# Expert steps written out, a ring of four token tiles, paired first maxima, and a first expert split by ScalarE and VectorE

### What is the reference?

```python
def attn(x, W_attn, W_out, b_out):          # 16 query heads of 16, 4 key/value heads, values of 64
    q, k, v = split(x @ W_attn)
    q, k = apply_rope(q), apply_rope(k)
    probs = softmax(einsum('bkgqd,bkld->bkgql', q, k) / 16 ** 0.5)
    return einsum('bkgql,bkle->bkgqe', probs, v).reshape(B, L, 1024) @ W_out + b_out

def ffn(x, gate_w, base_gate_up, base_down, expert_gate_up, expert_down):
    base_y = silu_mul(x @ base_gate_up) @ base_down        # 256 -> 2 * 512 -> 256
    w, idx = top_k(softmax(x @ gate_w), 2)                 # 8 experts, 2 of them per token
    comb = zeros(n, 8).at[..., idx].add(w / w.sum())
    out = sum(comb[:, e:e+1] * (silu_mul(x @ expert_gate_up[e]) @ expert_down[e]) for e in range(8))
    return out + base_y

xn = layernorm(x)                                          # x is 2 x 1024 x 256, fp32
return x + attn(xn, ...) + ffn(xn, ...)
```

### Which lines change?

The loops over expert tiles on every engine are written out; the buffer of incoming token rows has four places in place of two, and the store of a result tile follows one tile later in the queue of SyncE. In the tail, now the last 9 tiles, the first maxima's scores come as pairs of matmuls into two banks that are reduced in one instruction. For that, the up products of all tiles share one bank and the down products move to another. The first routed expert's weights are split in three parts by ScalarE (high) and VectorE (low) during base tiles 9 to 12, and GpSimd splits the others. x arrives in five pieces, the first of two tiles in place of four. The evictions and waits at the start of the base tiles are put in another order.

```diff
-TAIL = 14
+TAIL = 9
+XR = 4
+        X_PARTS = [(0, 2), (2, 4), (4, 8), (8, 12), (12, 16)]
-        xt_in = sb("xt_in", [P, 2, D])
-        fb = xt_in
+        fb = sb("fb", [P, 2, D])
+        xt_in = r_gt[:, 0:XR * D].rearrange("p (r d) -> p r d", r=XR)
...
+        ps_cm = ctx.enter_context(nc.psum_tensor("ps_cm", [P, 2 * 512], F32))
+        bank = [t[:, c * 512:(c + 1) * 512] for t in (ps_s, ps_f[0], ps_f[1], ps_cm) for c in range(2)]
+        ps_gate, ps_up, ps_y = (bank[1], bank[3]), bank[2], bank[4][:, 0:D]
...
+        W0 = 9
+        def expert_part(e, q):
+            o = e % RING * 2 * WS + q * (WS // 3)
+            return ring[:, o:o + WS // 3], ring[:, o + WS:o + WS + WS // 3], big[:, o + WS:o + WS + WS // 3]
-        fills = [[(v, j) for j in range(16)] for v in range(2)]
+        fills = [[(v, kt) for kt in range(8)] for v in range(2)]
...
-            def load_x(n, h, first=False):
-                if not first:
-                    sp.wait_ge(f_xtp, n - 1)
+            def load_x(n):
+                if n >= NT + XR:
+                    sp.wait_ge(f_xtp, n - XR + 1)
...
                 sp.wait_ge(w_split, split_by)
-                sp.dma_start(xt_in[:, h, :], xd[ds(n * P, P), :]).then_inc(f_xl[h], 16)
+                sp.dma_start(xt_in[:, n % XR, :], xd[n * P:(n + 1) * P, :]).then_inc(f_xl[n % XR], 16)
...
-            def move_xy(steps, n0):
-                with sp.Fori(0, steps // 2) as i:
-                    for h in range(2):
-                        n = i * 2 + (n0 + h)
-                        load_x(n + 2, (n0 + h) % 2)
-                        store_y(n - 1, (n0 + h + 1) % 2)
+            def move_xy(n0, n1):
+                for n in range(n0, n1):
+                    load_x(n + XR)
+                    store_y(n - 2, n % 2)
...
-            for e in range(RING):
+            pool.wait_ge(w_first_lo, 3)
+            pool.sem_inc(w_split, 1)
+            for e in range(1, RING):
                 split(e)
...
+                if t == NT - 1:
+                    ev_xT(0, 0)
                 if t:
                     a_qk_out(t - 1, 1 - t % 2)
...
-            n0 = 5
-            with act.Fori(0, (NF - TAIL - n0) // 2) as i:
-                for h in range(2):
-                    act_step(i * 2 + (n0 + h), 1 - h)
+            for n in range(5, NT):
+                act_step(n, n % 2)
+                if W0 <= n < W0 + 3:
+                    hi, _, raw = expert_part(0, n - W0)
+                    act.wait_ge(s_wexp[0], 32)
+                    nc.scalar.activation(hi, raw, ACT.Copy).then_inc(w_first_hi, 1)
+            for n in range(NT, NF - TAIL):
+                act_step(n, n % 2)
...
-            dve.wait_ge(a_lo, 2 * NT)
             low_xT(0, 0)
...
+                if W0 < n <= W0 + 3:
+                    hi, lo, raw = expert_part(0, n - W0 - 1)
+                    dve.wait_ge(w_first_hi, n - W0)
+                    V.tensor_tensor(lo, raw, hi.bitcast(F32), ALU.subtract).then_inc(w_first_lo, 1)
...
-            def reduce_one(v, j):
-                dve.wait_ge(t_p1, 16 * v + j + 1)
-                V.tensor_reduce(mpart[:, v % 2, j:j + 1], ps_misc, AX.X, ALU.max).then_inc(t_red, 1)
+            def reduce_first(v, kt):
+                dve.wait_ge(t_p1, 16 * v + 2 * kt + 2)
+                qt, kc = kt // 2, kt % 2
+                V.tensor_reduce(mpart[:, v % 2, 4 * qt:4 * qt + 4].rearrange("p (e k) -> p e k", k=2)[:, :, kc],
+                                ps_cm[:, :].rearrange("p (e k) -> p e k", e=2), AX.X, ALU.max).then_inc(t_red, 2)
...
             x_T(0, 0, None)
+            pe.wait_ge(b_split, 3)
+            pe.wait_ge(a_ro, NT + 1)
+            up(0, 0, 0, BASE)
             pe.wait_ge(a_ro, NT + 2)
+            up(0, 0, 1, BASE)
             pe.wait_ge(a_vev, NT)
-            pe.wait_ge(b_split, 3)
-            up(0, 0, 0, BASE)
-            up(0, 0, 1, BASE)
...
-            with pe.Fori(0, (NF - TAIL - NT - 1) // 2) as i:
-                e0 = slot_of(i * 2 + 1)
-                e1 = step(i * 2 + (NT + 1), 1, i * 16 + 32,
-                          lambda: slot_of(i * 2), e0, lambda: slot_of(i * 2 + 2))
-                step(i * 2 + (NT + 2), 0, i * 16 + 32, lambda: e0, e1, lambda: slot_of(i * 2 + 3))
+            for n in range(NT + 1, NF - TAIL):
+                e2 = step(n, n % 2, 16 * ((n + 1 - NT) // XR + 1), lambda: e0, e1, lambda: slot_of(n + 1 - NT))
+                e0, e1 = e1, e2
...
-            def fill(v, j):
-                qt, e, kc = j // 4, j // 2 % 2, j % 2
-                mm(ps_misc, QTs[e * ST:(e + 1) * ST, v % 4, qt * P:(qt + 1) * P],
-                   KT[e * ST:(e + 1) * ST, v // 4 % 2, kc * 512:(kc + 1) * 512], start=True, stop=True).then_inc(t_p1, 1)
+            def fill(v, kt):
+                qt, kc = kt // 2, kt % 2
+                for e in range(2):
+                    mm(bank[6 + e], QTs[e * ST:(e + 1) * ST, v % 4, qt * P:(qt + 1) * P],
+                       KT[e * ST:(e + 1) * ST, v // 4 % 2, kc * 512:(kc + 1) * 512], start=True, stop=True).then_inc(t_p1, 1)
```

More of the change, by code:

```diff
@@ L175, in build @@
         ps_f = [ctx.enter_context(nc.psum_tensor(f"ps_f{e}", [P, 2 * 512], F32)) for e in range(2)]
-        ps = [ctx.enter_context(nc.psum_tensor(f"ps{i}", [P, 512], F32)) for i in range(6, 8)]
-        bank = [t[:, c * 512:(c + 1) * 512] for t in (ps_s, ps_f[0], ps_f[1]) for c in range(2)] + [p[:, :] for p in ps]
+        ps_cm = ctx.enter_context(nc.psum_tensor("ps_cm", [P, 2 * 512], F32))
+        bank = [t[:, c * 512:(c + 1) * 512] for t in (ps_s, ps_f[0], ps_f[1], ps_cm) for c in range(2)]
+        ps_gate, ps_up, ps_y = (bank[1], bank[3]), bank[2], bank[4][:, 0:D]
         ps_ctx, ps_misc = bank[6], bank[7]
@@ L182, in build @@
         s_wexp = [sem(f"w_expert_in{i}") for i in range(E)]
+        w_first_hi, w_first_lo = sem("w_first_expert_high"), sem("w_first_expert_low")
         w_free, w_hi, w_split, b_hi, b_split = sem("w_place_free"), sem("w_high_parts"), sem("w_expert_split"), sem("w_base_high"), sem("w_base_split")
@@ L185, in build @@
         r_tab, f_xtl, f_htl = sem("r_tables_ready"), sem("f_xT_low_ready"), sem("f_hT_low_ready")
-        s_x = [sem(f"x_in{i}") for i in range(4)]
+        s_x = [sem(f"x_in{i}") for i in range(len(X_PARTS))]
         s_mem, s_fill = sem("constants_set"), sem("row_padding_set")
@@ L197, in build @@
         s_disp = sem("rows_dispatched")
-        f_xl = [sem(f"f_x_loaded{i}") for i in range(2)]
+        f_xl = [sem(f"f_x_loaded{i}") for i in range(XR)]
         f_xtp, f_xt = sem("f_xT_in_psum"), sem("f_xT_ready")
@@ L271, in _ @@
             xv = x.rearrange("b (t p) d -> p (b t) d", p=P)
-            for j in range(4):
-                sp.dma_start(xs[:, 4 * j:4 * j + 4, :], xv[:, 4 * j:4 * j + 4, :]).then_inc(s_x[j], 16)
+            for j, (t0, t1) in enumerate(X_PARTS):
+                sp.dma_start(xs[:, t0:t1, :], xv[:, t0:t1, :]).then_inc(s_x[j], 16)
                 if j == 0:
@@ L295, in _ @@
                 sp.dma_start(kb[rows, :, :], row_out[:, t, NH:NHK, :].rearrange("p (c e) k -> p c (e k)", e=2)).then_inc(a_qst[t % 2], 16)
-            def load_x(n, h, first=False):
-                if not first:
-                    sp.wait_ge(f_xtp, n - 1)
-                k = n - NT
-                split_by = sp.value_load(eready[0:1, k:k + 1] if isinstance(k, int) else eready[0:1, ds(k, 1)],
-                                         min_val=1, max_val=E)
+            def load_x(n):
+                if n >= NT + XR:
+                    sp.wait_ge(f_xtp, n - XR + 1)
+                split_by = sp.value_load(eready[0:1, n - NT:n - NT + 1], min_val=1, max_val=E)
                 sp.wait_ge(w_split, split_by)
-                sp.dma_start(xt_in[:, h, :], xd[ds(n * P, P), :]).then_inc(f_xl[h], 16)
+                sp.dma_start(xt_in[:, n % XR, :], xd[n * P:(n + 1) * P, :]).then_inc(f_xl[n % XR], 16)
             def store_y(n, h):
                 sp.wait_ge(f_ye, n + 1)
-                if isinstance(n, int) and n < NT:
+                if n < NT:
                     sp.dma_start(yd[n * P:(n + 1) * P, :], y_base[:, n % YR, :]).then_inc(f_yb[n % YR], 16)
                 else:
-                    sp.dma_start(yd[ds(n * P, P), :], y_sb[:, h, :]).then_inc(f_ys[h], 16)
+                    sp.dma_start(yd[n * P:(n + 1) * P, :], y_sb[:, h, :]).then_inc(f_ys[h], 16)
             def load_expert(e):
@@ L331, in _ @@
             sp.wait_ge(r_tab, 3)
-            def move_xy(steps, n0):
-                with sp.Fori(0, steps // 2) as i:
-                    for h in range(2):
-                        n = i * 2 + (n0 + h)
-                        load_x(n + 2, (n0 + h) % 2)
-                        store_y(n - 1, (n0 + h + 1) % 2)
-            for h in range(2):
[L340 to L345, removed]
+            for n in range(NT, NT + XR):
+                load_x(n)
+            store_y(NT - 3, (NT - 3) % 2)
+            def move_xy(n0, n1):
+                for n in range(n0, n1):
```

(65 more changed lines are left out.)

6 lines of the change are left out of this document (3 added, 3 removed).

### What does the profiler show before the change?

One profiled execution on the slowest core, in us unless ns is written; L12 is line 12 of the kernel. 1 busy time (PEld: TensorE's weight loads), 2 busy tenths in 40 slices (PEclk: granted clock), 3 DMA queues, 4 the chain that ended last, 5 costly groups with the idle time before them and its releaser, 6 DMA issues.

```text
span 936.7 us, 15127 instructions
## 1 busy us (share of the span) xinstructions
PE 888.5 (95%) x4822; PEld 482.9 (52%) x4823; DVE 622.7 (66%) x982; ACT 440.4 (47%) x723; POOL 636.4 (68%) x370
## 2 busy tenths in 40 slices
PE   4967999999989999899999999999999999999998
PEld 3646788887768677533333333333333333332587
DVE  5866655455445676577778777777777777773675
ACT  2741223222223222366666666666666666667300
POOL 5920779444431000299999999999999999999700
PEclk9987999999999999999999999999999999999999
DMA  9997531133551112312221121212332423101472
GB/s 335 321 284 241 179 113 51 45 118 118 158 145 45 40 40 63 86 40 64 64 57 59 39 75 46 62 48 63 102 95 70 119 68 97 35 30 35 127 233 73
DMA packets 128909, 95.58 MB, mean 102 GB/s; under 512 B 33168, under 2 KB 119440, under 8 KB 128848
## 3 DMA queue, kind: packets, MB, share of 16 engines
q1 hardware_dynamic: 120464, 75.84, 27.6%
q0 software_dynamic: 4736, 14.68, 4.8%
q10 hardware_dynamic: 3648, 4.27, 1.3%
HBM read 55.05 MB, written 39.71 MB: 101 GB/s over the span
## 4 chain that ended last, share of the span: by engine, by line
PE 45%; POOL 28%; issue 18%; DVE 3%; DMA 2%; ACT 1%; SPq 1%; ACTq 0%; POOLq 0%; DVEq 0%
POOL big L540 14%; POOL big L545 14%; PE ps_f L1118 10%; PE ps L1139 9%; PE ps_s L1118 4%; PE ps L1263 4%; PE ps_f L1315 3%; PE ps_s L1315 3%; PE ps_f L1125 2%; DMA xt_in<-xd 2%; PE ps_s L1249 2%; PE ps_f L1081 2%; PE ps L1230 1%; PE ps_s L1100 1%; PE ps_s L1077 1%
## 5 line engine op out<-in xcount | busy, mean ns | idle before, releaser
L945 DVE TENSOR_REDUCE mpart<-ps_f 128x2 f32<-128x1024 f32 x240 | 288.2, 1211 | 109.2 <-PE ps_f L1240 102.6
L696 ACT ACTIVATE big<-ps_s 128x1024 f32<-128x1024 f32 x256 | 261.7, 1022 | 123.0 <-PE ps_s L1249 106.3
L540 POOL TENSOR_TENSOR big<-big 128x1024 f32<-128x1024 f32 x128 | 299.0, 2368 | 0.5
L1263 PE MATMUL ps<-big,mid 128*64 128x512 f32 x1024 | 276.2, 617 | 4.1 <-ACT r_eq L671 0.4
L545 POOL TENSOR_TENSOR big<-big 128x1024 f32<-128x1024 f32 x64 | 150.9, 2363 | 114.9 <-ACT big L696 114.8
L1249 PEld LDWEIGHTS ps_s<-QT_r,KT_r 64*128 64x128 f32 x512 | 47.6, 183 | 169.5 <-ACT big L696 149.4
L1249 PE MATMUL ps_s<-QT_r,KT_r 64*128 64x512 f32 x512 | 127.6, 495 | 2.1 <-ACT big L696 0.9
L1263 PEld LDWEIGHTS ps<-big,mid 128*64 128x64 f32 x1024 | 51.5, 134 | 97.4 <-issue 96.5
L1240 PE MATMUL ps_f<-KT_r,QT_r 64*128 64x512 f32 x480 | 95.1, 393 | 0.0
L1118 PE MATMUL ps_f<-big_r,xT_hi 128*128 x232 | 76.8, 412 | 0.0
L1139 PE MATMUL ps<-big_r,wrk_r 128*128 x312 | 62.3, 298 | 6.1 <-DVE w_in_r L797 2.3
(11 more groups left out here) (159 smaller groups left out, 1296.5 us busy)
## 6 DMA issues: line engine op xcount, KB each, us to landing
qd<-big SPq DMA_DIRECT2D x16, 512.0 KB, 4.1
mid<-qd SPq DMA_DIRECT2D x32, 256.0 KB, 3.0
cd<-big SPq DMA_DIRECT2D x32, 256.0 KB, 2.1
big<-cd SPq DMA_DIRECT2D x14, 512.0 KB, 5.4
xt_in<-xd SPq DMA_DIRECT2D x39, 128.0 KB, 2.1
yd<-wrk SPq DMA_DIRECT2D x39, 128.0 KB, 1.7
big<-L_ffn_expert_gate_up SPq DMA_DIRECT2D x4, 1024.0 KB, 6.3
big<-L_ffn_expert_gate_up POOLq DMA_DIRECT2D x4, 1024.0 KB, 6.4
```

The costliest lines, as they stand in the source:

```text
L540: nc.gpsimd.tensor_tensor(o, o, probs[:, kt, :, :], ALU.add).then_inc(t_add, 1)
L696: nc.scalar.activation(probs[:, kt, :, :], ps_s[:, :].rearrange("p (h q) -> p h q", h=2), ACT.Exp, scale=SCALE).then_inc(t_e, 1)
L945: V.tensor_reduce(mpart[:, v % 2, 4 * qt:4 * qt + 4].rearrange("p (e k) -> p e k", k=2)[:, :, kc], ps_f[kc][:, :].rearrange("p (e k) -> p ...
L1263: last = mm(ps_ctx[e * DV:(e + 1) * DV, :], v_nat[:, lu // 4 % 2, kt, :], probs[:, kt, e, :], start=kt == 0, stop=kt == 7)
```

### How long did it take before?

| | us |
|---|---|
| median of 3 runs | 939.62 (935.85 to 939.78) |
| the profiled execution's own time | 938.66 |
| its span | 936.7 |
| TensorE matmuls busy | 888.5 (95%) |
| VectorE busy | 622.7 (66%) |
| ScalarE busy | 440.4 (47%) |
| GpSimd busy | 636.4 (68%) |
| span up to the first base tile's matmul | 58.4 |
| start of attention, read from the trace | about 386 |
| start of the output projection | 877.4 |

### What did the forecast say?

TensorE was taken to set the pace in the 386 us before the attention, at 5.2 us a tile. Gains for start, ring, loops, tail and clock were summed to 11 us, forecasting 929 us, range 921 to 937.

### Faster or slower?

The kernel now needs 1.7% less time.

The kernel after takes 921.62 us (median of 4 runs, 921.26 to 922.28) against 938.16 us for the kernel before, over its runs on record so far (4 runs, 935.85 to 939.78; the first three are those of the table above): a ratio of 0.9829, 95% interval 0.981 to 0.9849, faster by 16.5 us. The profiled execution's own time is 921.54 us, its span 919.7 us.

The account below looks back on a forecast made before the run.

Parts of the forecast that it names:

- the attention only shifted: Attention and output projection, the other 550 us of the span: they keep their instructions and should only shift.
- the ring's term: Routed tiles between 212 and 264 us: four places for token rows hide about 4 us of TensorE's 4.9 us standing.
- Base tiles start earlier: Shared experts' first matmul, at 58.35 us after 4.90 us idle: starts about 2 us earlier with its eviction before two copies.
- half a microsecond from the smaller first piece of x: Start of the kernel: the smaller first piece of x may add half a microsecond to the gain.
- The low clock may shorten: Between 58 and 98 us, clock 0.74 then 0.82: the low clock may shorten with the earlier start, 1 us.
- Without loops: Tiles before the attention: a few tenths of 5.2 us may go in some of 25 tiles, 1.5 us, a guess.
- The tail: Last tiles before the attention: pairs need 21 insertions instead of 37, with the same matmuls; counted as 2 us.
- The feared way to 945 us: Tail reductions delay VectorE 1 to 2 us per tile, look-ahead stalls the queue: over 15 us more; slower given 0.06.

### Why was the prediction right, and where its sizes were off?

The main cause, stated outright: the kernel gained 17.0 us of span because TensorE, which sets the pace before the attention, gets through its part there sooner; 12.1 us of that are busy time (888.5 to 876.4 us) and 4.9 us standing still. The largest portion, 6.1 us, comes from putting the first-maximum matmuls in as pairs, 16 insertions into the stream of large matmuls in place of 32. With them put back to single matmuls alone, the kernel took 928.15 us in place of 921.62 us, and the tail took the 94.1 us it had taken before in place of 88.0. About 2.6 us of the 6.1 need the two matmuls of a pair to lie in different halves of TensorE's rows, where they run at the same time; with both in the same half the kernel took 924.02 us, and 3.5 us of the gain were left. The other portions are 5.1 us at the start and 5.9 us over the routed tiles.

The forecast was 929 us, some 10 us below the kernel before; the measured time lies 16.5 us below it and 0.6 us inside the range of 921 to 937. Direction and place were right (the attention only shifted by 17.0 us). The sizes were not: two terms were too high by about 2 us together and three too low by about 8 us (the whole gain of the routed tiles taken for the ring's term). That the time still fell into the range is luck in part, as errors of both signs met:

- **Base tiles start earlier: 2 us, plus half a microsecond from the smaller first piece of x.** TensorE's idle time before the first matmul of the base tiles did shrink by 2.8 us (4.90 to 2.10). The half microsecond had the wrong sign: VectorE takes the statistics of tiles 2 and 3 ahead of the scaling of tiles 0 and 1, had to wait 2.45 us for the second piece, and the first transpose came at 9.51 us in place of 8.65 (9.16 to 10.12 us in six further traces with the smaller piece). The first base matmul came 1.69 us earlier in all.
- **The low clock may shorten: 1 us.** Mis-sized: it was worth 3.4 us. Before, TensorE ran its first base tile at 0.50 of its clock behind 4.90 us of idle time; after, with 2.10 us, at 1.00. From its first base matmul to the copying out of the first tile's result 17.33 us became 13.96. That idle time is the cause was shown by keeping it long: with the old order of the start alone (927.42 us) the clock fell again, and with 28 useless transposes put into the gap (925.66 us) it did not, although the first base matmul was as late; from that matmul to the copying out it took 13.62 us with the transposes, 15.84 without. It is a tendency and not a certainty: in the trace with two places for token rows the clock fell behind an idle time of 2.10 us as well, and the same 4.90 us cost 1.9 us over after with the old order where they cost 3.4 us in before. Nor is the size a constant of the kernel before: of seven of its runs, the two with a mean granted clock of 0.995 took 936.56 and 936.68 us, the five with 0.987 or 0.989 took 939.55 to 940.86 us, and the trace read here had 0.989. (In a second series of seven the two were less tied: 938.61 us at 0.995, 938.38 us at 0.989.)
- **A ring of four hides rows that landed late: 4 us.** Right in direction, but the ring's own share was over-sized and the rest had causes that the term did not name. Tiles 17 to 39 (tiles 0 to 15 are the base expert's, the others the routed experts') gained 5.9 us, 4.4 us of it on a single tile. Before that tile, the queue of SyncE spent 5.82 us on issuing seven loads for the attention, the row load behind them let TensorE wait 2.73 us, and then the clock fell to about half. With two places for token rows and the seven loads together (923.86 us) that tile lost 2.4 us, with the clock intact, and the routed tiles kept 3.5 us of the gain: the ring itself was worth 2.4 us. With two places and the loads issued one per tile (922.83 us), no tile lost anything and the span was 919.9 us against 919.7 us. Rows that really landed late, 7.1 us after their issue and next to loads of expert weights, cost 0.3 and 0.4 us on tiles 27 and 31; with two places this went too, as the row load no longer stood behind the store of a result, or as the loops were written out, which no run separates. In the Trainium skill, the page DMA: Bandwidth & Descriptors, section Issuing engines are not separate DMA queues, says that the sequencer's time to start a DMA is usually small beside the transfer. The row load itself agrees with that: 0.36 us to issue, about 3 us from issue to landing. But the seven loads ahead of it took 0.4 to 1.8 us each to issue, and one after another they were what the slowest tile waited for.
- **Without loops: 1.5 us, a guess.** It was about 0.2 us from tile 16 to tile 26, the gain of after over these ten tiles; a routed tile takes 5.30 us before and 5.29 us after. In this stretch no row came late, so hardly any of a loop's cost showed in the time.
- **The tail: 2 us.** The term that was off by the most; it measured 6.1 us. The 17 us over 37 insertions that the forecast started from are 0.46 us each, and that measure was right: over 5.28 us a tile (3.74 for the last) the tail cost 16.5 us before for 37 insertions and 10.4 us after for 21, 0.44 and 0.49 us an insertion. What failed is the discount: as a pair has the same matmuls and its reduction takes 1.21 us on VectorE, only 2 us were counted. A single first-maximum matmul and a pair both take 0.49 us; with both matmuls of the pair in the same 64 rows it took 0.73 us. The reductions took 1.22 us, as foreseen, and a tile with three insertions took 6.8 us on average (6.33 to 7.12) in place of 6.64, in part for them (the pairs' weight loads waited 1.5 us for them in four places); but there were some seven such tiles in place of twelve.

The feared way to 945 us did not come about: no tile of the tail took more than 0.5 us over the 6.64 us of before, where 1 to 2 us were feared, and the queue of loads and stores, looking four tiles ahead, waited once for an expert's split, for 0.3 us.

The Trainium skill, in TensorE: Matmul & The Clock Gate, section Part 3: Packing small matmuls — row/col tiling, says that matmuls whose contraction is shorter than the array can be placed on different row groups and run concurrently there. The two traces agree: 0.49 us for a pair in different row groups, 0.73 us in the same.

The first expert's split by ScalarE and VectorE shows no effect of its own: before, TensorE did not wait at the first routed tiles either (the kernel after is 5.05 us ahead at the last base tile and at the first routed tile alike). It was not tried alone. Neither was the first piece of x; that it costs 0.9 us at the first transpose is read from the traces, and how much of it lasted to the first base matmul stays open.

### What carries over to other kernels?

A short stop of the engine that sets the pace is to be priced twice: its own length, and the clock that may fall behind it (2.73 us of waiting cost a tile 4.4 us with the clock lost, a wait of 2.55 us cost 2.4 us with the clock kept). Look at what else the queue has to issue ahead of a late load before making the buffer deeper: spreading seven issues over seven tiles did with two places what four places did (span 919.9 and 919.7 us). And when small matmuls are inserted into a stream of large ones, count insertions as well as matmuls (pairs saved 3.5 us in the same row group), and put matmuls of half the rows together so that they lie in different row groups (2.6 us more). The pairs here wrote to different banks in both cases; what one bank would do is not shown.

### What did the runs show of the hardware that was not expected?

- A single matmul of 64 rows and 512 columns took 0.49 us; two took 0.49 us together in different row groups and 0.73 us in the same one, between matmuls of 128 rows.
- Useless work made a kernel faster: with the old order of the start, 28 transposes in an idle stretch kept the granted clock at 1.00 and shortened what came behind by 2.2 us.
- With the same 2.10 us of idle time before the first base matmul the clock stayed at 1.00 in the trace of after and fell to 0.50 in that of the kernel with two places for token rows.
- Issuing the same two loads of keys took SyncE's queue 2.36 us in the kernel before and 6.22 us in the kernel after, and the DMA engines were busy at the time in both (DMA share 0.98 or more).
